# Two chained 4096x4096 products with layer norms: the first product kept in bfloat16 and xmid formed later, the low-rank product on four row groups, the first x chunk in four pieces

**Profile.** How to read it: one execution, slowest core, us unless ns; L and a number is a source line. 1 busy time by engine, 2 the same in 40 slices (tenths; PEclk the granted TensorE clock), 3 DMA queues, 4 the chain that set the end, 5 groups by cost and what they waited for, 6 DMA issues and landing times.

```text
span 1050.0 us, 22850 instructions; the slowest of 8 cores (1042.3 to 1050.0 us)
## 1 busy us (share of the span) xinstructions
PE 976.0 (93%) x9168; PEld 864.9 (82%) x9168; DVE 462.4 (44%) x793; ACT 323.0 (31%) x932; POOL 87.2 (8%) x164
## 2 busy tenths in 40 slices
PE   2569999999999999999997889999999999999994
PEld 1458888887888888888986778888888888888884
DVE  6986666686666677765765520000000000003444
ACT  4961111111111111112755542222222222225554
POOL 0021000000000000000010002011111110010010
PEclk9659999999999999999998999999999999999997
DMA  8999999999999999998999955954433445557899
GB/s 274 326 272 254 257 249 240 245 250 251 264 252 231 229 247 260 255 260 219 305 233 288 276 106 79 166 82 81 64 64 68 67 67 81 83 86 254 296 314 335
DMA packets 40505, 216.03 MB, mean 206 GB/s; under 512 B 5184, under 2 KB 5712, under 8 KB 22736
## 3 DMA queue, kind: packets, MB, share of 16 engines
q0 software_dynamic: 21392, 82.36, 44.5%
q1 hardware_dynamic: 16704, 117.51, 33.8%
q10 hardware_dynamic: 2304, 14.69, 3.4%
HBM read 250.76 MB, written 31.46 MB: 269 GB/s over the span
## 4 chain that ended last, share of the span: by engine, by line
PE 79%; DMA 12%; DVE 3%; issue 3%; ACT 1%; DVEq 0%; SPq 0%; ACTq 0%
PE pm L327 76%; DMA stage<-mw 5%; DMA xmid<-stage 4%; DMA stage<-x 3%; DMA mo<-x 1%; PE pm L387 1%; DVE bnst L465 1%; DVE psj L489 1%; PE pt L313 1%; ACT fm L782 0%; PE pk L364 0%; PE pk L321 0%; ACT wr L853 0%; DVE fm L616 0%; DVEq L904 0%
## 5 line engine op out<-in xcount | busy, mean ns | idle before, releaser
L327 PE MATMUL pm<-wr,fm 128*128 128x256 bf16 x7936 | 890.7, 274 | 1.9 <-DVE wr L503 1.2
L327 PEld LDWEIGHTS pm<-wr,fm 128*128 128x128 bf16 x7936 | 773.7, 98 | 94.8 <-issue 3.2
L789 ACT ACTIVATE junk<-mo 128x256 bf16<-128x256 bf16 x128 | 53.3, 416 | 354.7 <-DVE mo L509 354.3
L489 DVE TENSOR_REDUCE psj<-stage 128x64 bf16<-128x2048 int32 x64 | 145.9, 2281 | 6.2 <-DMA stage<-mw 5.7
L595 DVE TENSOR_REDUCE st<-acc 128x2 f32<-128x32 f32 x8 | 1.5, 182 | 319.5 <-ACT junk L816 319.5
L810 ACT ACTIVATE mo<-pm 128x256 bf16<-128x256 f32 x128 | 49.1, 383 | 268.5 <-PE pm L387 268.5
L509 DVE SCALAR_TENSOR_TENSOR mo<-pm,mo 128x256 bf16<-128x256 f32 x128 | 53.9, 423 | 111.0 <-PE pm L327 110.9
L503 DVE TENSOR_TENSOR wr<-wr,bm 128x1024 int32<-128x1024 int32 x64 | 78.4, 1225 | 8.0 <-DMA wr<-bw 1.0
L257 POOL DMA_DIRECT2D wr<-bw x64 | 34.6, 558 | 412.2 <-PE pm L327 314.3
L782 ACT COPY fm<-pt 128x1024 bf16<-128x1024 bf16 x64 | 62.2, 1012 | 21.3 <-PE pt L313 20.7
L257 POOL DMA_DIRECT2D wr<-bu x60 | 33.8, 577 | 390.7 <-PE pm L387 317.6
(11 more groups left out here) (69 smaller groups left out, 345.4 us busy)
## 6 DMA issues: line engine op xcount, KB each, us to landing
stage<-mw SPq DMA_DIRECT2D x64, 1024.0 KB, 14.0
wr<-bw POOLq DMA_DIRECT2D x64, 512.0 KB, 26.0
wr<-bu POOLq DMA_DIRECT2D x60, 512.0 KB, 12.9
mo<-x SPq DMA_DIRECT2D x16, 1024.0 KB, 15.9
stage<-x SPq DMA_DIRECT2D x16, 1024.0 KB, 13.9
xmid<-stage ACTq DMA_DIRECT2D x14, 1024.0 KB, 15.4
fm<-xmid POOLq DMA_DIRECT2D x8, 1024.0 KB, 14.6
y<-stage SPq DMA_DIRECT2D x7, 1024.0 KB, 9.7
```

The costliest lines, as they stand in the source:

```text
L327: ins = e.matmul(bank[:, 0:NS], fm[:, i * 4096 + k * 128:i * 4096 + (k + 1) * 128], slot(4 * t + c)[:, u * NS:(u + 1) * NS], start=(k == 0 ...
L489: e.tensor_reduce(out=psj[:, (q % 4) * 64:(q % 4 + 1) * 64], in_=mslot(q).rearrange("p (g w) -> p g w", w=32), axis=AX.X, op=ALU.add).then ...
L789: e.activation(junk[:, :], moblk(j, i), AF.Square, accum_out=accq(j, i)).then_inc(a_q, 1)
```

**Old kernel.**

| what | value |
|---|---|
| time, median of 3 runs | 1054.93 us (1054.84 to 1055.53) |
| the profiled execution: time, span of its slowest core | 1051.65 us, 1050.0 us |
| spans of the eight cores | 1042.3 to 1050.0 us |
| PE busy, share of the span | 976.0 us, 93% |
| DVE, ACT, POOL busy | 462.4, 323.0, 87.2 us |
| DMA read and written | 250.76 MB, 31.46 MB: 269 GB/s over the span |

**Task.**

```python
def attn(data, mask, weight, bias):          # 4096 x 4096, mask counted in 32 x 32 blocks
    bm = mask.reshape(Nb, 32, Kb, 32).sum(axis=(1, 3)) > 0
    w = (weight.reshape(Nb, 32, Kb, 32) * bm[:, None, :, None]).reshape(N, K)
    return jnp.einsum('bsk,nk->bsn', data, w) + bias

def ffn(x, W_up, gate_w, expert_bias, lora_A, lora_B):     # 4 experts, rank 8
    top1 = jnp.argmax(x @ gate_w.T + expert_bias, axis=-1)
    one_hot = jax.nn.one_hot(top1, 4)
    z = jnp.einsum('nh,erh->ner', x, lora_A)
    d = jnp.einsum('ner,ehr->neh', z, lora_B)
    return x @ W_up.T + jnp.einsum('neh,ne->nh', d, one_hot)

x = x + _layernorm(attn(_layernorm(x), mask, weight, bias))     # xmid
x = x + _layernorm(ffn(_layernorm(x), W_up, gate_w, expert_bias, lora_A, lora_B))
```

**Modification.**

- The first product's bfloat16 values are stored to a new DRAM tensor `att`: of each chunk but the last, the first 14 column tiles after tile 13, the last two after tile 15. `sq3` waits for these stores where it overwrites the product. The stores of xmid out of `stage` in the middle are gone, and an x load no longer waits for one.
- During the second product 28 pieces of 128 x 1024 (x and `att`) are loaded back, VectorE forms xmid from them, and it is stored. The weights of the last tile, which lie in the same part of `stage`, are loaded after that; the wait ahead of the weights of tile 2 of the second product is gone.
- For the last 104 of the 128 blocks of the second product the low-rank product comes first and for four blocks together: four matmuls of 32 rows each, on four row groups of TensorE, into four PSUM banks. z is held four times, B on 128 partitions, and eight banks are used in turn. The first 24 blocks keep the 33rd matmul.
- The first x chunk is loaded in four pieces ahead of everything else on its queue, and the next chunk's loads wait for them.

```diff
-    i_bb = nc.dram_tensor("bb", [32, D], F32, kind="ExternalInput").ap()
+    i_bb = nc.dram_tensor("bb", [128, D], F32, kind="ExternalInput").ap()
+    d_att = nc.dram_tensor("att", [T, D], BF16, kind="Internal").ap()
...
-        zpb = sb("zpb", [128, 32], BF16)
+        zpb = sb("zpb", [128, 128], BF16)
...
+        banks8 = [pt[0][:, :].bitcast(F32), pt[1][:, :].bitcast(F32), pk[0][:, :], pk[1][:, :]] + [b[:, :] for b in pm]
+        fbank = lambda n: (pm[n % 4][:, 0:NS] if n < N4 else banks8[(n - N4) % 8][:, 0:NS])
...
+        rx = lambda p: stage[:, (p % 2) * 1024:(p % 2 + 1) * 1024]
+        ra = lambda p: stageb[:, 4096 + (p % 2) * 1024:4096 + (p % 2 + 1) * 1024]
...
         def sync_prog(e):
-            e.dma_start(out=identb[:, :], in_=i_id[:, :]).then_inc(d_const[0], 16)
+            def load_x0():
+                for u in range(4):
+                    e.dma_start(out=xin(0)[:, u * 1024:(u + 1) * 1024],
+                                in_=i_x[0:128, u * 1024:(u + 1) * 1024]).then_inc(d_x0[u], 16)
...
             def load_x(c):
...
+                    if c == 1:
+                        e.wait_ge(d_x0[2 * h], 16)
+                        e.wait_ge(d_x0[2 * h + 1], 16)
...
-            for c in range(4):
+            load_x0()
+            e.dma_start(out=identb[:, :], in_=i_id[:, :]).then_inc(d_const[0], 16)
+            for c in range(1, 4):
...
-                        e.wait_ge(d_xm[s], 16 * (i // 2))
...
+            def load_back(p):
+                i, u = p // 4, p % 4
+                if p >= 2:
+                    e.wait_ge(d_rs[p % 2], 16 * (p // 2))
+                e.dma_start(out=rx(p), in_=i_x[i * 128:(i + 1) * 128, u * 1024:(u + 1) * 1024]).then_inc(d_rx[p % 2], 16)
+                if u == 0:
+                    e.wait_ge(d_am[i], 16)
+                    e.wait_ge(d_at[i], 16)
+                e.dma_start(out=ra(p), in_=d_att[i * 128:(i + 1) * 128, u * 1024:(u + 1) * 1024]).then_inc(d_ra[p % 2], 16)
+            def store_xmid(p):
+                i, u = p // 4, p % 4
+                e.wait_ge(v_rc, p + 1)
+                e.dma_start(out=d_xmid[i * 128:(i + 1) * 128, u * 1024:(u + 1) * 1024], in_=rx(p)).then_inc(d_rs[p % 2], 16)
+            e.wait_ge(v_n3, 2 * (TC - 1))
+            e.wait_ge(a_sq3, 2 * (TC - 1))
+            load_back(0)
+            load_back(1)
+            for p in range(4 * (TC - 1)):
+                store_xmid(p)
+                if p + 2 < 4 * (TC - 1):
+                    load_back(p + 2)
...
-                        e.wait_ge(d_xm[0], 16 * 4)
-                        e.wait_ge(d_xm[1], 16 * 4)
-                        e.wait_ge(v_n3, 14)
-                        e.wait_ge(a_sq3, 14)
+                        for b in range(2):
+                            e.wait_ge(d_rs[b], 16 * 2 * (TC - 1))
...
-                e.wait_ge(d_xm[(i % 2) * 2 + h], 16 * (i // 2 + 1))
+                for u in range(2):
+                    e.wait_ge(d_rs[u], 16 * (2 * i + h + 1))
...
-                e.dma_start(out=bbj[0:32, b * NS:(b + 1) * NS],
-                            in_=i_bb[:, j * NS:(j + 1) * NS]).then_inc(d_bb[b], 16)
+                w = 32 if j < 3 else 128
+                e.dma_start(out=bbj[0:w, b * NS:(b + 1) * NS],
+                            in_=i_bb[0:w, j * NS:(j + 1) * NS]).then_inc(d_bb[b], 16)
...
-            for t in list(range(3, JN + 3)) + [2 * JN - 1] + list(range(JN + 3, 2 * JN - 1)):
-                if t == JN + 2:
-                    e.wait_ge(v_res, 11)
+            for t in list(range(3, 2 * JN - 3)) + [2 * JN - 1, 2 * JN - 3, 2 * JN - 2]:
...
+            def lora4(n0):
+                for r in range(4):
+                    n = n0 + r
+                    j, i = FFN[n]
+                    if n < N4 + 4:
+                        if r < 2:
+                            e.wait_ge(a_tev, 8 * TC)
+                        else:
+                            e.wait_ge(v_zt, TC)
+                    else:
+                        e.wait_ge(a_ev, 2 * (n - 8 if n >= N4 + 8 else N4 - 4 + r) + 2)
+                    if POS[5, j, i] == TILE_HEAD[JN + j]:
+                        e.wait_ge(d_bb[bslot(j)], 16 if j == JN - 1 else 16 * (j // 3 + 1))
+                for r in range(4):
+                    j, i = FFN[n0 + r]
+                    e.matmul(fbank(n0 + r), zfm[32 * r:32 * r + 32, i * 128:(i + 1) * 128],
+                             bbj[32 * r:32 * r + 32, bslot(j) * NS:(bslot(j) + 1) * NS], start=True, stop=False)
+            def ffn_block(n):
+                j, i = FFN[n]
+                t = JN + j
+                if (n - N4) % 4 == 0:
+                    lora4(n)
+                for c in range(4):
+                    if POS[5, j, i] == TILE_HEAD[t]:
+                        if j == JN - 1:
+                            e.wait_ge(d_wl, 16 * 4)
+                        else:
+                            e.wait_ge(d_w[(4 * t + c) % RING], w_cnt(4 * t + c))
+                    for u in range(CK):
+                        k = c * CK + u
+                        ins = e.matmul(fbank(n), fm[:, i * 4096 + k * 128:i * 4096 + (k + 1) * 128],
+                                       slot(4 * t + c)[:, u * NS:(u + 1) * NS], start=False, stop=(k == KC - 1))
+                ins.then_inc(t_mm, 1)
...
-                ffn_block(j, i)
+                if n < N4:
+                    ffn_early(j, i)
+                else:
+                    ffn_block(n)
...
         def vector_prog(e):
             def ln1_stats(c, h):
...
-                e.wait_ge(d_x[(c % 4) * 2 + h], 16 * (c // 4 + 1))
+                if c > 0:
+                    e.wait_ge(d_x[(c % 4) * 2 + h], 16 * (c // 4 + (c % 4 > 0)))
...
+                    if c == 0 and u % 2 == 0:
+                        e.wait_ge(d_x0[2 * h + u // 2], 16)
...
-                e.tensor_tensor(out=zpb[:, :].rearrange("p (x r) -> p x r", r=8),
+                e.tensor_tensor(out=zpb[:, 0:32].rearrange("p (x r) -> p x r", r=8),
...
+                e.wait_ge(v_gate, b + 6)
+                e.tensor_copy(out=zpb[:, 32:128].rearrange("p (c r) -> p c r", r=32),
+                              in_=zpb[:, 0:32].unsqueeze(1).broadcast_to([128, 3, 32])).then_inc(v_gate, 1)
...
-                e.tensor_copy(out=zfm[0:32, i * 128:(i + 1) * 128],
-                              in_=pk[i % 2][:, :].bitcast(BF16)[0:32, 512:640]).then_inc(v_zt, 1)
+                e.tensor_copy(out=zfm[:, i * 128:(i + 1) * 128],
+                              in_=pk[i % 2][:, :].bitcast(BF16)[:, 512:640]).then_inc(v_zt, 1)
...
+            for p in range(4 * (TC - 1)):
+                i, u = p // 4, p % 4
+                e.wait_ge(d_rx[p % 2], 16 * (p // 2 + 1))
+                e.wait_ge(d_ra[p % 2], 16 * (p // 2 + 1))
+                e.scalar_tensor_tensor(out=rx(p), in0=ra(p), scalar=s2(R, i, 1), in1=rx(p),
+                                       op0=ALU.mult, op1=ALU.add).then_inc(v_rc, 1)
...
                 e.activation(junk[:, :], moblk(j, i), AF.Square, accum_out=accq(j, i)).then_inc(a_q, 1)
+                if j == JA - 1 and i < TC - 1:
+                    e.dma_start(out=d_att[i * 128:(i + 1) * 128, 0:JA * NS],
+                                in_=mo[:, i * 4096:i * 4096 + JA * NS]).then_inc(d_am[i], 16)
+                if j == JN - 1 and i < TC - 1:
+                    e.dma_start(out=d_att[i * 128:(i + 1) * 128, JA * NS:D],
+                                in_=mo[:, i * 4096 + JA * NS:(i + 1) * 4096]).then_inc(d_at[i], 16)
...
             def sq3(i, h):
-                n = (i % 2) * 2 + h
...
-                    e.dma_start(out=d_xmid[i * 128:(i + 1) * 128, h * HALF:(h + 1) * HALF],
-                                in_=xhalf(i, h)).then_inc(d_xm[n], 16)
+                    e.wait_ge(d_at[i] if h else d_am[i], 16)
...
-                e.activation(out=moblk(j, i), in_=pm[s % 4][:, 0:NS], func=AF.Identity,
+                e.activation(out=moblk(j, i), in_=fbank(n), func=AF.Identity,
...
-                e.activation(out=junk[:, :], in_=pm[s % 4][:, 0:NS], func=AF.Square,
+                e.activation(out=junk[:, :], in_=fbank(n), func=AF.Square,
```

More of the change, by code:

```diff
@@ L59 @@
 GATE = [8, 12, 15, 18, 21, 24, 27, 30]
+N4 = len(FIRST)
 ZT = [9, 13, 16, 19, 22, 25, 28, 31]
@@ L124, in build_program @@
         d_x = [sem("d_x%d" % n) for n in range(8)]
+        d_x0 = [sem("d_x0%d" % n) for n in range(4)]
         d_mask = [sem("d_mask%d" % n) for n in range(4)]
@@ L128, in build_program @@
         d_xr = [sem("d_xr%d" % n) for n in range(4)]
-        d_xm = [sem("d_xm%d" % n) for n in range(4)]
+        d_am = [sem("d_am%d" % n) for n in range(TC - 1)]
+        d_at = [sem("d_at%d" % n) for n in range(TC - 1)]
+        d_rx = [sem("d_rx%d" % n) for n in range(2)]
+        d_ra = [sem("d_ra%d" % n) for n in range(2)]
+        d_rs = [sem("d_rs%d" % n) for n in range(2)]
+        v_rc = sem("v_rc")
         d_xf = [sem("d_xf%d" % n) for n in range(6)]
@@ L239, in sync_prog @@
```

(16 more changed lines are left out.)

**Outcome.** Run time went up by 7.0%.

The changed kernel takes 1130.39 us (median of four runs, 1125.69 to 1151.89) against 1054.88 us before: 1.0703 times as long, 95% interval 1.0661 to 1.0744. The profiled execution took 1125.69 us, 74.0 us more than the profiled one of before (1051.65 us).

What follows compares the result with a forecast made beforehand. It took xmid stores to bound the middle, TensorE the second product, and x and mask loads the start; 13 + 6 + 2 = 21 us, 1054.9 to 1034 us, range 1022 to 1046 us.

Steps and rivals of the forecast that it cites:

- 13 us in the middle: Between the two products: xmid stores leave the loop, smaller stores begin earlier; 13 us back of about 19 us.
- 6 us from the row groups: Second product, TensorE-bound: 104 of 128 low-rank products regrouped, 11.4 us; 2.9 us remain if four run at once; 6 us taken.
- 2 us at the start: Start: first bn_stats waits 13.35 us for x; most of the earlier start is lost to the mask wait; 2 us taken.
- nothing to pay for forming xmid: Second product: VectorE and much of the DMA time are free, so forming xmid should cost nothing.
- Much of the DMA time is free: Second product: the ground given, with VectorE also free, for forming xmid at no cost.
- worst case: Late product stores of seven rows land late, ScalarE holds each: 7 x 5 = 35 us, 1069 us; slower by over 0.2%: 0.06.
- The 13.35 us: Start: the first bn_stats was said to wait 13.35 us for x, before a 26.60 us mask wait at the first product.

**Why the prediction was wrong.**

It forecast 1034 us as a sum of three gains: 13 us in the middle, 6 us from the row groups, 2 us at the start, and nothing to pay for forming xmid during the second product. Measured was 1130.39 us for 1054.88 us.

**The main cause: the forming was priced at nothing because VectorE and the DMA engines had time there, and what waits for its end was not looked at.** The buffers of the forming lie where the last tile's weights go, so these weights wait until the last of 28 pieces is stored, at 966.5 us, and the weights and B of the two tiles ahead of it stand behind them in GpSimd's queue. TensorE needed them at 931 us and stood still for 64.3 us until 995 us (44.8 to 64.3 us on the eight cores): 64.3 of the 74 us that the profiled execution lost. Twice this was moved on the chip: with 16 of the 28 pieces formed (x alone was added for the other chunks) the last piece was stored at 842 us, before the weights were due, and the kernel took 1066.39 us, 1.3% over the kernel before on the same chip in place of 7.0%; with all pieces through four buffers in place of two, and the same bytes, the last piece was stored 56 us earlier, TensorE waited 54.6 us less for B, and the kernel took 1075.31 us, 2.35% over. The wait ahead of the last tiles was 6.9 us there; what was left of the loss is mainly 19 us of idle time around 500 us and 8.1 us for B ahead of the first group of four. With the product's part undone and all else kept it took 1053.98 us for 1051.79 us before. TensorE was full from 700 to 900 us in the changed kernel and in the two runs with 16 pieces and with four buffers, so the added traffic did not slow it by itself. With neither stores of the product nor forming the kernel took 1036.88 us: what the change gives without these two is 14.9 us, where 21 us were forecast.

**Why the forming took 327 us.** "Much of the DMA time is free" was read from a share of 0.46 with the weights alone. What should have been asked is how much of it the pieces take. In the changed kernel, 640 to 760 us, queue by queue (packets, MB, share of the 16 engines' time) and by issue (count, KB each, median us to landing):

```profile
q0 software_dynamic: 3600, 10.82, 59.3%
q1 hardware_dynamic: 3587, 10.99, 33.4%
...
wr<-bu POOLq DMA_DIRECT2D x21, 512.0 KB, 21.2
stage<-x SPq DMA_DIRECT2D x8, 512.0 KB, 10.5
xmid<-stage SPq DMA_DIRECT2D x8, 512.0 KB, 15.9
```

Eight pieces took 33.4% of 120 us, 5.0 us of all engines for one and 140 us for 28. With the weights at 0.46, an estimate is 140 / 0.54 = 259 us, from 640 us to 899 us: even with the engines always full that leaves some 30 us, up to the need at 931 us, for the weights to land. The run with four buffers, at a share of 0.96, took 270 us. With two buffers a piece also has to wait for the store two before it. Such a store took 15 to 22 us beside a burst of weights, 5.9 to 9.9 us between two bursts, and 5.5 to 6.7 us from 906 to 955 us, when GpSimd was stuck and loaded nothing. The Trainium skill ("Trainium Kernel Development and Optimization", Key Constraints) says that the queues of SyncE, ScalarE and GpSimd share the same 16 engines and interleave; the trace agrees: 59.3% and 33.4% of them in the same 120 us.

**The stores of the product, which the prediction took for harmless except in its worst case, cost 18 us before the middle began.** The worst case was looked for in the late stores of all seven chunks, each holding ScalarE (35 us). It came in the first one only, and in the weights. The chain of the changed kernel there (start us, length us, what), and ScalarE's wait (total us, times, longest):

```profile
451.84 37.95 DMA wr<-bw
...
493.92 19.81 DMA att<-mo
```

```profile
ACT mo L898 <- DMA att<-mo: 12.6, 1, 12.6
```

The loads of weights issued from 440 to 520 us, before and after (count, KB each, median us to landing):

```profile
wr<-bw POOLq DMA_DIRECT2D x4, 512.0 KB, 19.5
```

```profile
wr<-bw POOLq DMA_DIRECT2D x4, 512.0 KB, 25.2
```

Seven stores of 896 KB were queued within 21 us while the last masks and weights of the first product came in through full engines. Such weights took 19.5 us before and now 25.2 us, the last 37.95 us, and TensorE waited for them; then chunk 0's late store, queued behind the big ones, took 19.81 us, ScalarE could not overwrite the product before it landed, and TensorE waited 10.9 us for the normed chunk. Without these stores and the forming TensorE was full there from 500 us on and idle for 0.5 us from 450 to 500 us, as before.

**The middle was right.** The step was that the stores of xmid hold TensorE there. TensorE's idle time from 550 to 650 us fell from 15.0 to 1.1 us, for a forecast of 13 us, and was 14.9 us again with these stores put back; the granted clock there, 0.90 and 1.00 before, was 1.00 throughout. The gain was real, and the waits that the same transfer made elsewhere were six times as long (64.3 + 17.7 + 5.4 = 87.4 us for 13.9 us).

**The row groups gave half of what was forecast, and lost it again.** Two pieces of the chain before, eight blocks apart, and two of the changed kernel, also eight blocks apart (start us, length us, what):

```profile
956.74 3.49 PE pm L327 x32
...
985.56 3.49 PE pm L327 x32
```

```profile
1011.54 14.08 PE pm L462 x128
...
1040.14 14.08 PE pm L462 x128
```

Eight blocks took 28.82 us before and take 28.60 us now: 0.11 us saved for each group of four, 2.9 us for 26, where 6 us were forecast. The timeline of the changed kernel, matmuls and then weight loads (start us, length us):

```profile
1039.85 0.29 PE L446 MATMUL pm<-bbj,zfm 32*128 32x256 bf16 x4
```

```profile
1039.84 0.10 PEld L446 LDWEIGHTS pm<-bbj,zfm 32*128 32x128 bf16 x4 [0.21 <-issue]
1040.07 6.01 PEld L462 LDWEIGHTS pm<-wr,fm 128*128 128x128 bf16 x56
```

Four matmuls, each 278 ns long by the records, start and end within 0.29 us: they do run at once. One after the other, 0.11 us apart as in the chain before, they would have taken some 0.6 us. But the weight loads pause for 0.21 us ahead of the four, so that a group costs 28.60 - 8 x 3.495 = 0.64 us for two, 0.32 us, against 4 x 0.11 us for the four it replaces. The Trainium skill ("TensorEngine Tiling (Array Packing)", Key Properties) says that a change of the tiling mode drains TensorE; the pause agrees with that. And a group needs B at its start, that of the three later blocks too: with the product's part undone TensorE waited 3.1 us for it ahead of the last tiles (none to 3.1 us on the eight cores), in the changed kernel 5.3 us at the first group.

**The start gave nothing, where 2 us were forecast.** The 13.35 us that the prediction took for the wait of the first bn_stats belong to the second chunk: in VectorE's timeline before, the first statistics begin at 9.28 us, and those of the second chunk at 15.86 us, when that load has landed. In four pieces the first statistics begin at 6.15 us, but the first chunk is whole only at 13.33 us and the next one is asked for half by half behind it; its statistics begin at 17.09 us, and the first product at 74.90 us for 73.20 us. On the eight cores the first product begins at 73.1 to 76.9 us, before at 73.2 to 75.4 us, so a loss of a microsecond is not clear of the spread of the cores. Together with the row groups' wait, less what the groups gain, it can make up the 0.3% (2.2 us) that the kernel without the product's part loses; no run takes the two apart.

**What to carry to other kernels.**

A transfer that is taken out of a busy stage and put into a stage with "free" DMA time has a deadline there: find the first consumer of its buffers, and what stands behind it in its queue, and set the engines' time for all pieces against it, the share already used taken off. For a chain of load, compute and store through few buffers count one landing under load for every step, not the idle one. And a store that is begun early competes with the loads that the stage before it still needs.

**What was not expected of the hardware.**

Alternating between full matmuls and groups on four row groups cost some 0.2 us of pause for each group, about twice the 0.11 us that one matmul takes in the stream; the group costs 0.32 us in all. A load of weights reads 1 MB in float32 and writes 512 KB in bfloat16, and the profile counts what is written (10.82 MB for 21 loads and their B): engines at a share of 0.94 show 181 GB/s from 700 to 750 us, where the start of the kernel, which loads x without a change of type, shows 338 GB/s at a share of 1.00. Such a load took 0.593 x 120 / 21 = 3.4 us of all 16 engines (that queue's B loads included). At 338 GB/s the megabyte that it reads would take 3.1 us and the half that it writes 1.6 us, so its price is nearer to what it reads. After the 64.3 us wait TensorE came back at a granted clock of 0.50 (995 to 999 us), the lower of its two levels, and was at 0.98 from 999 to 1001 us; the first 64 matmuls took 8.88 us in place of 7.09 us.
